# Attention probabilities in two homes, V's two parts in one stationary block, and O's bias on the residual rows

### What is the reference?

```python
# L0, heads of 32 features
q, k, v = x @ Wq.T, x @ Wk.T, x @ Wv.T + bv
scores = einsum('bqhd,bkhd->bhqk', q, k) * 384**-0.5 + 2 * adj
p = nan_to_num(softmax(where(any(scores != 0, -1), scores, -inf)))
x = layernorm(x + einsum('bhqk,bkhd->bqhd', p, v) @ Wo.T + bo)
# L1, two layers, h = x at first
u_left  = (h @ (h @ W_left[l].T).T) / sqrt(384)
u_right = (h @ (h @ W_right[l].T).T) / sqrt(384)
u = u_left * triu(adj, 0) + u_right * triu(adj, 1).T
e = exp(u) * adj
ctx = (e / (sum(e, -1) + 1e-10)) @ (h @ W_lin[l].T + b_lin[l])
h = relu(ln_a[l] * (ctx - mean) / (std + 1e-3) + ln_b[l])
out = layernorm(x + h)
```

### Which lines change?

The transposed probabilities of odd pairs get a second home, in the part of `stack` that the first four heads' queries and keys have left. V's high and low parts of a head stand in one 128-column block (`v_two`), so that one product gives both; the top and the bottom half of the result are added when the heads' output is split, now in two halves by 64 partitions. O's bias is added by GpSimd to the residual rows instead of by a product. The left and right weights of the graph layers are used unturned, and in the u stage `h` is the stationary side and `m` the moving one, 384 columns at a time. The steps stand in another order.

```diff
-    BIAS = [bv, bo] + [b_lin[l] for l in range(LAYERS)]
-    BV, BO, BL = 0, 1, 2
-
-
-
-    VAL = [0, 128, 224, 352]
-    SLOT = [VAL[j] - HD * j for j in range(PER)]
-    VW = VAL[-1] + HD
+    BIAS = [bv] + [b_lin[l] for l in range(LAYERS)]
+    BV, BL = 0, 1
+
+
+
+    BLOCKS = 7
+    VW = PAIRS * BLOCKS * HD
+    FIRST = [0, 3 * HD]
+    HALVES = [slice(0, P // 2), slice(P // 2, P)]
     SLICES = len(MATS) * HC
+    NATURAL = {f(l) for l in range(LAYERS) for f in (LEFT, RIGHT)}
...
-        pt_hi = qk_part[:, 0, :, :]
-        pt_lo = qk_part[:, 1, :, :]
 
 
         stack = sb("stack", [P, 2, HEADS, N], F32R)
         SR = 3 * HD
+        pt_hi = [qk_part[:, 0, :, :], stack[:, 0, 0:PER, :]]
+        pt_lo = [qk_part[:, 1, :, :], stack[:, 1, 0:PER, :]]
         PARTS = 3
         bias_rows = sb("bias_rows", [P, H], BF16)
         bias_pick = sb("bias_pick", [P, len(BIAS)], BF16)
-        v_hi = sb("v_hi", [P, NT, HC, VW], F32R)
-        v_lo = sb("v_lo", [P, NT, HC, VW], F32R)
+        v_two = sb("v_two", [P, NT, VW], F32R)
+        o_rest = sb("o_rest", [P, N])
...
-        m_hi = sb("m_hi", [P, 2 * HC, N], F32R)
-        m_lo = sb("m_lo", [P, 2 * HC, N], F32R)
+        m_hi = sb("m_hi", [P, HC, 2 * N], F32R)
+        m_lo = sb("m_lo", [P, HC, 2 * N], F32R)
...
+        def w_source(i):
+
+            if natural(i):
+                return w_slice(i)[0]
+            return w_bank(i)[:, 0:H].rearrange("p (c o) -> p c o", c=HC)
+
+        def w_part(w, i):
+
+            if natural(i):
+                return w[:, i // HC, i % HC, :]
+            return w[:, i // HC, :, i % HC * P:(i % HC + 1) * P]
+
+        def m_part(m, c):
+
+            return m[:, c, :].rearrange("p (b s n) -> p b s n", b=NT, s=2)
+
+        def m_source(b):
+
+            return b[:, :].rearrange("p (s b n) -> p b s n", s=2, b=NT)
...
             "sp": [
-                ("XT",), ("QK", 0), ("QK", 1), ("QK", 2), ("store",), ("V",), ("AT",),
+                ("XT",), ("QK", 0), ("store",), ("QK", 1), ("QK", 2), ("V",), ("AT",),
             ],
             "pe": [
-                ("XT",), ("QK", 0), ("QK", 1), ("ht", 0), ("m", 0, 0), ("QK", 2), ("S", 0), ("m", 0, 1),
-                ("m", 0, 2), ("S", 1), ("V",), ("u", 0), ("S", 2), ("lin", 0), ("T", 0), ("ctx", 0), ("S", 3),
-                ("PV", 0), ("T", 1), ("ht", 1), ("PV", 1), ("T", 2), ("S", 4), ("m", 1, 0), ("S", 5),
-                ("lin", 1), ("PV", 2), ("T", 3), ("m", 1, 1), ("m", 1, 2), ("PV", 3), ("T", 4), ("u", 1),
-                ("PV", 4), ("T", 5), ("PV", 5), ("O",), ("ctx", 1), ("AT",),
+                ("XT",), ("QK", 0), ("QK", 1), ("ht", 0), ("QK", 2), ("S", 0), ("m", 0, 0), ("S", 1), ("m", 0, 1),
+                ("m", 0, 2), ("V",), ("u", 0), ("lin", 0), ("S", 2), ("T", 0), ("ctx", 0), ("S", 3), ("T", 1),
+                ("ht", 1), ("PV", 0), ("S", 4), ("T", 2), ("PV", 1), ("lin", 1), ("S", 5), ("m", 1, 0),
+                ("m", 1, 1), ("T", 3), ("m", 1, 2), ("PV", 2), ("PV", 3), ("T", 4), ("u", 1), ("T", 5), ("PV", 4),
+                ("PV", 5), ("O",), ("ctx", 1), ("AT",),
             ],
             "act": [
-                ("XT",), ("QK", 0), ("zc",), ("ht", 0), ("QK", 1), ("m", 0, 0), ("m", 0, 1), ("QK", 2),
-                ("m", 0, 2), ("S", 0), ("V",), ("S", 1), ("u", 0), ("e", 0), ("lin", 0), ("T", 0), ("S", 2),
-                ("z", 0), ("T", 1), ("ht", 1), ("S", 3), ("PV", 1), ("T", 2), ("m", 1, 0), ("lin", 1), ("S", 4),
-                ("T", 3), ("m", 1, 1), ("m", 1, 2), ("S", 5), ("PV", 3), ("T", 4), ("T", 5), ("u", 1),
-                ("PV", 5), ("e", 1), ("AT",),
+                ("XT",), ("QK", 0), ("zc",), ("QK", 1), ("ht", 0), ("QK", 2), ("S", 0), ("m", 0, 0), ("S", 1),
+                ("m", 0, 1), ("m", 0, 2), ("V",), ("u", 0), ("e", 0), ("lin", 0), ("T", 0), ("S", 2), ("z", 0),
+                ("T", 1), ("ht", 1), ("S", 3), ("T", 2), ("PV", 1), ("lin", 1), ("S", 4), ("m", 1, 0), ("m", 1, 1),
+                ("T", 3), ("S", 5), ("m", 1, 2), ("PV", 3), ("T", 4), ("T", 5), ("PV", 5), ("u", 1), ("e", 1),
+                ("AT",),
             ],
             "dve": [
-                ("XT",), ("zc",), ("QK", 0), ("ht", 0), ("QK", 1), ("m", 0, 0), ("residual",), ("S", 0),
-                ("m", 0, 1), ("store",), ("m", 0, 2), ("QK", 2), ("S", 1), ("V",), ("N", 0), ("u", 0), ("N", 1),
-                ("e", 0), ("lin", 0), ("S", 2), ("ctx", 0), ("T", 0), ("z", 0), ("N", 2), ("T", 1), ("S", 3),
-                ("ht", 1), ("S", 4), ("PV", 1), ("T", 2), ("N", 3), ("m", 1, 0), ("lin", 1), ("S", 5), ("T", 3),
-                ("m", 1, 1), ("N", 4), ("m", 1, 2), ("PV", 3), ("T", 4), ("N", 5), ("u", 1), ("T", 5),
-                ("PV", 5), ("e", 1), ("O",), ("ctx", 1), ("LN",),
+                ("XT",), ("zc",), ("QK", 0), ("QK", 1), ("ht", 0), ("S", 0), ("S", 1), ("N", 0), ("m", 0, 0),
+                ("residual",), ("QK", 2), ("m", 0, 1), ("m", 0, 2), ("store",), ("V",), ("u", 0), ("N", 1),
+                ("e", 0), ("lin", 0), ("S", 2), ("ctx", 0), ("T", 0), ("z", 0), ("S", 3), ("N", 2), ("T", 1),
+                ("ht", 1), ("S", 4), ("N", 3), ("lin", 1), ("PV", 1), ("T", 2), ("m", 1, 0), ("S", 5), ("m", 1, 1),
+                ("T", 3), ("N", 4), ("m", 1, 2), ("N", 5), ("T", 4), ("PV", 3), ("T", 5), ("u", 1), ("PV", 5),
+                ("e", 1), ("O",), ("ctx", 1), ("LN",),
             ],
             "pool": [
-                ("affine",), ("residual",), ("keep",), ("e", 0), ("ctx", 0), ("e", 1), ("O",), ("ctx", 1),
+                ("affine",), ("residual",), ("keep",), ("e", 0), ("ctx", 0), ("V",), ("e", 1), ("O",), ("ctx", 1),
                 ("AT",),
...
-        def v_view(v, n, a):
-
-            o = VAL[2 * a]
-            return v[:, n, :, o:o + 160].rearrange("p c (j w) -> p c j w", w=32)[:, :, 0:5:4, :]
-
-        def v_src(n, a):
-            return bank[2 + n][:, 0:H].rearrange("p (c j w) -> p c j w", c=HC, w=HD)[:, :, 2 * a:2 * a + 2, :]
+        def v_part(n, part):
+
+            return v_two[:, n, :].rearrange("p (g b w) -> p g b w", b=BLOCKS, w=HD)[:, :, 2 * part:2 * part + 5:4, :]
+
+        def v_src(n):
+            return bank[2 + n][:, 0:H].rearrange("p (g i w) -> p g i w", g=PAIRS, w=HD)
+
+        def ov(g):
+            return ov_bank[:, g % 2 * N:(g % 2 + 1) * N]
...
+                        if c == 0 and not first_a:
+                            sp.wait_ge(pv_used, at(ta - 1, PAIRS, PAIRS))
...
                     if name == "PV":
                         g, = arg
-                        c = g // 2
-                        if g % 2 == 0:
-                            if c > 0:
-                                pe.wait_ge(ot_lo, at(ta, HC, c))
-                            else:
-                                pe.wait_ge(qk_lo, at(ta, HC, HC))
+                        if g == 0:
+                            pe.wait_ge(qk_lo, at(ta, HC, HC))
+                        elif g % 2 == 0:
+                            pe.wait_ge(ot_lo, at(ta, HC, g // 2))
                         for i in range(2):
-                            j = 2 * (g % 2) + i
-                            sl = slice(SLOT[j], SLOT[j] + P)
                             pe.wait_ge(pt_hi_s, at(ta, HEADS, 2 * g + i + 1))
+                            two = [v_two[:, kt, BLOCKS * HD * g + FIRST[i]:BLOCKS * HD * g + FIRST[i] + P]
+                                   for kt in range(NT)]
                             for kt in range(NT):
-                                rh = pt_hi[:, 2 * i + kt, :]
-                                pe.matmul(ov_bank[:, 0:N], v_hi[:, kt, c, sl], rh, start=j == 0 and kt == 0, stop=False)
-                                pe.matmul(ov_bank[:, 0:N], v_lo[:, kt, c, sl], rh, start=False, stop=False)
+                                pe.matmul(ov(g), two[kt], pt_hi[g % 2][:, 2 * i + kt, :], start=i == 0 and kt == 0, stop=False)
                             pe.wait_ge(pt_lo_s, at(ta, HEADS, 2 * g + i + 1))
                             for kt in range(NT):
-                                mm = pe.matmul(ov_bank[:, 0:N], v_hi[:, kt, c, sl], pt_lo[:, 2 * i + kt, :],
-                                               start=False, stop=j == PER - 1 and kt == NT - 1)
+                                mm = pe.matmul(ov(g), two[kt], pt_lo[g % 2][:, 2 * i + kt, :],
+                                               start=False, stop=i == 1 and kt == NT - 1)
                         mm.then_inc(pv_used, 1)
...
-                            bias(o, BO, True)
                             for c in range(HC - 1):
                                 mm3(o, xo_hi[:, c, ns], xo_lo[:, c, ns], w_hi[:, O_, c, :], w_lo[:, O_, c, :],
-                                    False, False)
+                                    c == 0, False)
...
-                        for half in range(2):
-                            k = 2 * u + half
-                            w, m = (LEFT(l), k) if k < HC else (RIGHT(l), k - HC)
```

(148 more changed lines are left out.)

### What does the profiler show before the change?

How to read it: one execution, slowest core, us unless ns; L and a number is a source line. 1 busy time by engine, 2 the same in 40 slices (tenths; PEclk the granted TensorE clock), 3 DMA queues, 4 the chain that set the end, 5 groups by cost and what they waited for, 6 DMA issues and landing times.

```text
span 2369.9 us, 53403 instructions
## 1 busy us (share of the span) xinstructions
PE 2205.5 (93%) x16218; PEld 2094.7 (88%) x16218; DVE 1702.3 (72%) x5476; ACT 1517.6 (64%) x4831; POOL 382.9 (16%) x560
## 2 busy tenths in 40 slices
PE   6799999999999999999999999999999999999985
PEld 5789989989989989989989989989989989989985
DVE  4577777777777777777777777777777777777773
ACT  4567766667766667766667766667766667766662
POOL 0010111110111110111110111110111111111111
PEclk8899999999999999999999999999999999999997
DMA  6112222112222111222111222111222111222100
GB/s 167 42 40 48 64 64 64 37 44 48 64 64 64 38 44 46 64 64 64 40 44 44 64 64 64 41 44 43 64 64 64 42 44 42 64 64 64 36 23 14
DMA packets 132450, 128.45 MB, mean 54 GB/s; under 512 B 21808, under 2 KB 132416, under 8 KB 132416
## 3 DMA queue, kind: packets, MB, share of 16 engines
q1 hardware_dynamic: 132416, 128.03, 22.1%
HBM read 39.86 MB, written 12.58 MB: 22 GB/s over the span
## 4 chain that ended last, share of the span: by engine, by line
PE 51%; ACT 18%; DVE 17%; issue 8%; SPq 3%; DMA 1%; ACTq 1%; POOL 1%; DVEq 0%; POOLq 0%
PE bank L439 9%; PE bank L434 8%; PE bank L435 8%; ACT junk L714 8%; ACT prob L719 5%; DVE prob L910 4%; PE bank L554 4%; SPq L402 3%; DVE qk_part L916 3%; PE bank L533 2%; PE bank L424 2%; PE bank L425 2%; PE bank L426 2%; PE bank L550 2%; PE bank L551 2%
## 5 line engine op out<-in xcount | busy, mean ns | idle before, releaser
L719 ACT ACTIVATE prob<-prob,nmax 128x256 f32<-128x256 f32 x768 | 378.8, 494 | 0.0
L714 ACT ACTIVATE junk<-prob 128x256 bf16<-128x256 f32 x768 | 316.5, 412 | 37.9 <-DVE nmax L893 2.8
L434 PE MATMUL bank<-h_hi,w_hi 128*128 128x256 f32 x1152 | 299.3, 288 | 16.4 <-ACT h_hi L755 15.0
L1082 POOL TENSOR_TENSOR ex<-ex,adjT 128x256 f32<-128x256 f32 x128 | 92.9, 748 | 1285.6 <-ACT ex L794 1285.6
L435 PE MATMUL bank<-h_hi,w_lo 128*128 128x256 f32 x1152 | 293.4, 283 | 0.0
L893 DVE CUSTOM_DVE_ANT_0 prob<-bank,adj_in 128x256 f32<-128x256 f32 x768 | 278.6, 418 | 16.3 <-issue 12.1
L730 ACT ACTIVATE qk_part<-bank 128x512 fp32r<-128x512 f32 x384 | 206.7, 590 | 123.5 <-PE bank L533 89.4
L916 DVE TENSOR_TENSOR qk_part<-bank,qk_part 128x512 fp32r<-128x512 f32 x384 | 246.1, 682 | 44.3 <-ACT qk_part L730 40.4
L777 ACT ACTIVATE m_hi<-bank 128x512 fp32r<-128x512 f32 x192 | 114.5, 596 | 254.2 <-PE bank L439 254.2
L910 DVE TENSOR_SCALAR prob<-prob,rsum 128x256 f32<-128x256 f32 x768 | 248.7, 387 | 6.8
L434 PEld LDWEIGHTS bank<-h_hi,w_hi 128*128 128x128 f32 x1152 | 218.1, 189 | 24.5 <-ACT h_hi L755 21.2
(11 more groups left out here) (130 smaller groups left out, 6037.4 us busy)
## 6 DMA issues: line engine op xcount, KB each, us to landing
stack<-qk_part SPq DMA_DIRECT2D x1152, 64.0 KB, 2.0
xin<-in_x_dram SPq DMA_DIRECT2D x32, 384.0 KB, 3.7
x<-in_x_dram SPq DMA_DIRECT2D x32, 384.0 KB, 3.5
out_dram<-cz SPq DMA_DIRECT2D x32, 384.0 KB, 2.8
adj_in<-in_adj_dram SPq DMA_DIRECT2D x32, 256.0 KB, 2.7
prob<-in_L_gnn_Wq_dram SPq DMA_DIRECT2D x3, 192.0 KB, 2.4
prob<-in_L_gnn_Wk_dram SPq DMA_DIRECT2D x3, 192.0 KB, 3.7
prob<-in_L_gnn_Wv_dram SPq DMA_DIRECT2D x3, 192.0 KB, 4.7
```

Of the source, the lines that this page charges most:

```text
L434: pe.matmul(o, lh, rh, start=k == 0, stop=False)
L714: act.activation(junk[:, :], prob[:, g % 2, h % 2, n, :], ACT.Abs, accum_out=asum[:, h, n:n + 1]).then_inc(s_abs, 1)
L719: act.activation(p, p, ACT.Exp, bias=nmax[:, h, n:n + 1], scale=-1.0, accum_out=esum[:, h, n:n + 1]).then_inc(s_exp, 1)
```

### How long did it take before?

| | before |
|---|---|
| time, median of 3 runs | 2371.2 us (2369.84 to 2371.79) |
| the profiled execution's own time | 2371.62 us, its span 2369.9 us |
| TensorE busy | 2205.5 us (93%), 16218 matmuls |
| VectorE busy | 1702.3 us (72%) |
| ScalarE busy | 1517.6 us (64%) |
| GpSimd busy | 382.9 us (16%) |
| granted TensorE clock, mean | 0.987 of full speed |

### Did it help?

The kernel now needs 18.5% more time.

The changed kernel takes 2808.1 us (median of four runs, 2806.9 to 2810.3), the kernel before 2370.6 (now the median of four): a ratio of 1.185, with a 95% interval of 1.1835 to 1.1863. It is 437 us slower, where 2195 us were forecast.

The account below looks back on a forecast made before the run. The prediction took TensorE to bound the kernel: 5.3 us of 71 saved a sample, 171 us over 32 samples, with VectorE's new delays and the second home's gain cancelling, gave 2195 us, between 2130 and 2265.

Parts of the forecast that it names:

- TensorE bounds the kernel.: Whole loop: TensorE, busy 66.3 us of a 69.5 us stretch, was taken to set the sample's time of about 71 us.
- TensorE's savings: Per sample: probabilities times V 2.8 us, u stages 2.2 us, bias products 0.35 us less; together 5.3 us of 71.
- the bias products: O's bias on TensorE: two products of 384 columns go, saving 0.35 us a sample.
- VectorE's new delays: Joining the heads' output on VectorE: 3.8 us more a sample, its delays assumed to cancel against the second home's gain.
- what the second home gives: Next transposes go ahead of the last pair's products, removing part of TensorE's idle 3.2 us in 69.5.
- The longer join: Joining the heads' output on VectorE: three subtractions of 425 ns a sample become twelve on half the partitions, 3.8 us more.
- one rival: New order and VectorE's longer chain leave TensorE waiting over 6 us more a sample, about 2390 us; slower given 0.04.

### Why was the prediction wrong?

The main cause of the slower time is the store's new place in SyncE's list. It stands between the copies of the first and of the other two groups of queries and keys, and its data are ready only after VectorE's last m step; SyncE waits 13.2 us a sample, with 24 copies behind it. With the store put back behind the copies the kernel took 2520.8 us instead of 2808.1, so this place accounts for 287 of the 437 us; with the store in its new place but its data computed early it took 2514.3 (one run). The old kernel with nothing but the store moved went from 2371 to 2492 us.

Point by point:

- *"TensorE bounds the kernel."* This is the step that failed first. It was read from TensorE's busy time, 66.3 us of a stretch of 69.5 (93% of the whole span). With the changed arithmetic in the old lists and the old, short join of the heads' output (which leaves the odd pairs and V's low parts out of the result, but none of TensorE's products), TensorE had all of its savings and the kernel took 2368.9 us against 2370.8, a ratio of 0.9993 (0.9983 to 1.0003). By the traces, what sets a sample's 71 us is a chain in the order of the lists: SyncE issues the copies for 23 us, ScalarE may split the first probabilities only when they have landed, 24.7 us after the first copy, and from there ScalarE, VectorE and TensorE hand each pair of heads to one another for some 32 us. Both stretches are as long in that run as before. No engine of that chain is full. The Trainium skill (Perfetto Trace Analysis, Identifying the Most-Contended Engine) says that the matmuls' busy share is no good measure of how near TensorE is to its peak, and judges by the share of peak arithmetic and by the weight loads' busy share instead. Here the weight loads were 88% busy before and would have misled in the same way.
- *The sizes of TensorE's savings* were about right: 0.119 us for each of 24 products left out and 3.22 us for a u stage instead of 4.19, against 0.118 and 3.1 forecast; the 0.35 us for the bias products were not read by themselves. Off the chain they are worth nothing: with the short join in the old lists TensorE was busy 7.6 us less in two samples and idle 7.6 us more.
- *VectorE's new delays* were set to cancel against what the second home gives. The longer join was sized rightly on VectorE (1.7 us instead of 0.42); ScalarE's second copy in each join, 0.37 us, was not counted; and the cancelling was wrong. The old kernel with the long join alone took 2511 us, 140 more, with the next split behind the join in the lists of both engines. With the changed arithmetic in the old lists the long join cost 168 us (2537.0 against 2368.9). What the second home gives was not measured by itself.
- *The new lists* were passed over as one rival, with TensorE waiting 6 us a sample and 2390 us; in the changed kernel TensorE stands idle 19 us of a sample's 85. The store's place was not mentioned, although SyncE's queue stood with 3% in the chain that ended last of the kernel before. The place and the moment at which the data are ready are both in the lists.

Down the path from the changed kernel: the store's data early gives 294 us (2808.1 to 2514.3, one run), the short join 30 more (2484.1), the front part of the lists as before 101 more (2382.8; there the store stands last again), and 12 us are left to the 2370.6 of before. The parts overlap: the long join is worth 168 us in the old lists and 30 in the new ones. Why is not shown: there ScalarE already waits 7.1 us a sample for the first group's copies, and a join also stands behind the next pair's split, the first in ScalarE's list and the second in VectorE's. So the front part and the join are each shown to cost; their shares depend on the order in which they are taken away. The front part puts the third split of queries and keys ahead of the m steps, where ScalarE has nothing to do until the copies land; that this wait is how it costs is read from the trace, not shown by a run of its own.

TensorE's fall to half clock is in large part a consequence. The granted clock fell from 1.00 to 0.50 (2.4 to 1.2 GHz) within the 8.6 us in which TensorE waited, and products were longer (two at 0.43 us instead of 0.24) from the end of the wait for some 9 us; with the store's data early the mean clock rose from 0.902 to 0.952 by itself. What it costs alone was not separated, but the old kernel with the long join lost its 140 us at a mean clock of 0.985, the same as before within 0.002. The Trainium skill (TensorE: Matmul & The Clock Gate, The HAM clock gate) has two levels, with the lower one after idle time. The trace agrees: 0.50 behind the wait.

### What carries over to other kernels?

A busy share of 93% does not name the bound: ask what each engine waits for, and whether an engine with slack stands in the chain; two runs, one with work taken off the busy engine and one with work added to the idle one, tell it. In a queue that is served in order, as SyncE's was here, a transfer belongs behind everything that is ready earlier: follow its data to the step that makes them, in every list. Work split by partitions kept its price per instruction here (414 to 427 ns on VectorE for 64 partitions, 425 for 128), so cutting one instruction into two halves by partitions doubled the cost.

### What did the runs show of the hardware?

- SyncE took about 0.64 us for each copy of 64 KB that it issued (36 in 23.1 us), so copies that land 2.0 us after their issue (median) make a serial stretch of 23 us in every sample.
- VectorE took 414 to 427 ns for 64 x 256 elements and 425 ns for 128 x 256; ScalarE 373 ns for 64 x 256 against 368 for 128 x 256.
- While TensorE stood still, from 1062.6 to 1071.1 us, the granted clock fell from 1.00 to 0.50. It stayed at 0.50 while the engine was busy 1.94 and then 2.60 of 4 us, and was back at 1.00 from 1080 on.
